# The router of a mixture of experts inside an attention loop: its rows turned with the query's rows, its results in another PSUM bank, eight tiles normalised on ScalarE

### What is the reference?

```python
# x: (16, 128, 128), ctx: (16, 77, 96), float32; 16 heads of 8; 8 experts, two per row
x = x + tanh(g_xattn[0]) * attention0(layernorm(x), ctx)      # first attention
x = x + tanh(g_ffn[0])   * experts(layernorm(x))              # router, 2 of 8 experts
x = x + tanh(g_xattn[1]) * attention1(layernorm(x), ctx, mask)
x = x + tanh(g_ffn[1])   * channel_mix(layernorm(x))

def experts(x):                       # 2048 rows of 128
    probs = softmax(x @ router_w.T)   # 8 columns
    topk_w, sel = top_k(probs, 2)
    h = einsum('td,eid->tei', x, w1)  # 256 + 256 columns per expert
    y = h[..., 256:] * silu(h[..., :256])
    return einsum('tei,ehi,te->th', y, w2, combine(sel, topk_w))
```

### What does the change do?

For quarters 0 and 1 the normalisation goes from VectorE to ScalarE (two tiles at the end of each of slots 7, 8, 11 and 12, with a shift that VectorE makes). TensorE turns these two tiles beside the next tile's xn in bank 0, in slots 8, 9, 12 and 13, and ScalarE evicts all three turned tiles in one copy of 384 columns. The logits and positions go to spare columns of bank 1, where the weighing accumulates, and stand just before the weighing; VectorE copies the logits to SBUF before it takes the top two. Nothing of the router stands before the scores any more. Positions and rows come in slots 12 and 16 (before: 10 and 14), the third join in slot 15 (14), the statistics of tile 11 in slot 15; the third quarter is normalised behind slot 16 (before: in slot 15), and its further steps follow later too. Scatters begin in slot 13 (before: 11) and come as 2, 2, 2, 2, 4, 4 in slots 13 to 18 (before 2, 2, 2, 2, 3, 3, 2 in 11 to 17). The filling matmuls of the loop are placed anew: 12 instead of 14 in slots 8 to 15. The two weights of each row of quarter 1 are worked out in the experts' phase (before: in slot 15).

```diff
-        work = sb("work", [P, 3, 2, D])
-        xn, xnT, qT = (work[:, i] for i in range(3))
+        work = sb("work", [P, 2, 2, D])
+        xn, qT = (work[:, i] for i in range(2))
+
+        turned = sb("turned", [P, 2, 3, D])
+        xnT = turned[:, :, 2]
+        PAIR_SLOTS = {8: 0, 9: 2, 12: 4, 13: 6}
...
-            FILLS = ({1: 2, 8: 2, 10: 3, 12: 6, 14: 3, 16: 4, 17: 4} if layer == 0 else
+            FILLS = ({1: 2, 11: 5, 13: 2, 15: 5, 16: 4, 17: 4} if layer == 0 else
...
+                    turn_rows(pe, t - 1)
                     pe.transpose(xn_ps, xn[:, t % 2, :], ident[:]).then_inc(xnT_done, 1)
...
-                        before_scores(pe, t)
...
+                        before_weigh(pe, t)
...
                 def columns(t):
                     act.wait_ge(xnT_done, t + 1)
-                    act.copy(xnT[:, t % 2, :], xn_ps).then_inc(xnT_ready, 1)
+                    if layer == 0 and t - 1 in PAIR_SLOTS:
+                        act.copy(turned[:, t % 2].rearrange("p i d -> p (i d)"), bank[0][:, 0:3 * P]
+                                 ).then_inc(xnT_ready, 1)
+                    else:
+                        act.copy(xnT[:, t % 2, :], xn_ps).then_inc(xnT_ready, 1)
...
+                    before_divide(dve, t)
...
-                    if stage(t, 3):
-                        statistics(g, u, t)
+                    if layer == 1 and stage(t, 3):
+                        statistics(t - 3)
+                    if layer == 0:
+                        for b in {14: (), 15: (11,), 16: (12, 13)}.get(t, (t - 3,) if stage(t, 3) else ()):
+                            statistics(b)
...
-            SLOTS = ((8, 9, 10), (12, 13, 14))
-            COUNT_SLOT = 15
+            JOIN_SLOTS = (6, 10, 15, 18)
+            TOP_SLOTS, PLACE_SLOTS = (10, 14), (12, 16)
 
...
-            def xT_ps(q):
-                if q < QH:
-                    return scores_ps[:].rearrange("p (g c) -> p g c", g=RG)[:, :, XC:XC + P]
-                return spare(3, 0, 512).rearrange("p (i t) -> p i t", i=4)
+            xT_ps = spare(3, 0, 512).rearrange("p (i t) -> p i t", i=4)
 
             def lg_ps(q):
-                return spare(0, LC, 4 * E) if q < QH else spare(3, 0, 4 * E)
+                return bank[1][:, 2 * P:2 * P + 4 * E] if q < QH else spare(3, 0, 4 * E)
 
             def pos_ps(q):
-                return spare(1, LC, 4 * E) if q < QH else spare(3, 0, 4 * E)
+                return bank[1][:, 3 * P:3 * P + 4 * E] if q < QH else spare(3, 0, 4 * E)
...
-                SCATTERS = {11: ((0, 0), (0, 1)), 12: ((1, 0), (1, 1)), 13: ((2, 0), (2, 1)), 14: ((3, 0), (3, 1)),
-                            15: ((4, 0), (4, 1), (5, 0)), 16: ((5, 1), (6, 0), (6, 1)), 17: ((7, 0), (7, 1))}
+                SCATTERS = {13: ((0, 0), (0, 1)), 14: ((1, 0), (1, 1)), 15: ((2, 0), (2, 1)), 16: ((3, 0), (3, 1)),
+                            17: ((4, 0), (4, 1), (5, 0), (5, 1)), 18: ((6, 0), (6, 1), (7, 0), (7, 1))}
...
-                    if 11 <= t < 18:
+                    if 13 <= t < 17:
                         b, k = Pool.SCATTERS[t][0]
...
-                        Pool.deviations(pool, (t - 6) // 4)
-                    if t == 10:
+                    if t in JOIN_SLOTS:
+                        Pool.deviations(pool, JOIN_SLOTS.index(t))
+                    if t == 12:
                         pool.wait_ge(cleared, 16 * CLEARS)
-                    if 11 <= t < 18:
-                        for b, k in Pool.SCATTERS[t][1:]:
+                    if t >= 13:
+                        for b, k in Pool.SCATTERS[t][1 if t < 17 else 0:]:
                             Pool.scatter(pool, b, k)
...
+                def turn_rows(pe, t):
+                    if t in PAIR_SLOTS:
+                        b = PAIR_SLOTS[t]
+                        pe.wait_ge(xrn_ready, b + 2)
+                        for i in range(2):
+                            pe.transpose(bank[0][:, P * i:P * i + P], xrn[:, b + i, :], ident[:])
+
+                def pair_logits(pe, t):
+                    b = PAIR_SLOTS[t]
+                    pe.wait_ge(att0["xnT_ready"], t + 2)
+                    for i in range(b % 4, b % 4 + 2):
+                        mm = pe.matmul(lg_ps(b // 4)[:, E * i:E * i + E], turned[:, (t + 1) % 2, i % 2, :], router_T[:],
+                                       start=True, stop=True)
+                    if b % 4:
+                        mm.then_inc(lg_done, 1)
...
-                def before_scores(pe, t):
-                    if t == 0:
-                        return
-                    passed = [sum(1 for s in SLOTS if s[k] < t) for k in range(3)]
-                    if passed[0]:
-                        pe.wait_ge(xT_read, passed[0])
-                    if passed[1]:
-                        pe.wait_ge(top_step, TOP * (passed[1] - 1) + 8)
-                    if passed[2]:
-                        pe.wait_ge(pos_read, passed[2])
-                    pieces = (Tensor.transpose_rows, Tensor.logits, Tensor.positions)
-                    for q in range(QH):
-                        for k in range(3):
-                            if SLOTS[q][k] == t:
-                                pe.wait_ge(att0["shifted"], 3 * t)
-                                if (q, k) == (0, 2):
-                                    pe.wait_ge(consts, CONSTS)
-                                pieces[k](pe, q)
-                    if t == COUNT_SLOT:
-                        pe.wait_ge(att0["shifted"], 3 * t)
-                        Tensor.count(pe, 0)
+                def before_weigh(pe, t):
+                    if t in PAIR_SLOTS:
+                        Tensor.pair_logits(pe, t)
+                    if t in TOP_SLOTS:
+                        pe.wait_ge(lg_read, TOP_SLOTS.index(t) + 1)
+                    if t + 1 in PLACE_SLOTS:
+                        if t + 1 == PLACE_SLOTS[0]:
+                            pe.wait_ge(consts, CONSTS)
+                        Tensor.positions(pe, PLACE_SLOTS.index(t + 1))
+                    if t in PLACE_SLOTS:
+                        pe.wait_ge(pos_read, PLACE_SLOTS.index(t) + 1)
...
                 def after_slot(pe, t):
                     if t == B:
-                        pe.wait_ge(att0["shifted"], 3 * B)
+                        Tensor.count(pe, 0)
                         Tensor.transpose_rows(pe, QH)
                     if t == B + 1:
+                        Tensor.logits(pe, QH)
                         Tensor.pack(pe, 0)
-                        Tensor.logits(pe, QH)
-                    if t == B + 2:
-                        Tensor.positions(pe, QH)
 
                 def last_quarter(pe, turn):
                     turn(pe, (4, 5))
+                    Tensor.positions(pe, QH)
...
+                def shifts(dve, q):
+                    tiles = slice(4 * q, 4 * q + 4)
+                    dve.wait_ge(att0["rstd_ready"], RSTD_STEPS * (q + 1))
+                    dve.scalar_tensor_tensor(shift[:, tiles], mv[:, tiles, 0], -1.0, rstd[:, tiles],
+                                             ALU.mult, ALU.mult).then_inc(shift_ready, 1)
...
                 def columns(dve, q):
-                    dve.wait_ge(xT_done, q + 1)
-                    if q < QH:
-                        dve.wait_ge(att0["scored"], 2 * SLOTS[q][0] + 2)
+                    dve.wait_ge(xT_done, q - QH + 1)
+                    dve.wait_ge(lg_done, q)
+                    dve.tensor_copy(xrT[:].rearrange("p (i d) -> p i d", i=4), xT_ps).then_inc(xT_read, 1)
+
+                def read_logits(dve, q):
+                    dve.wait_ge(lg_done, q + 1)
                     if q:
-                        dve.wait_ge(lg_done, q)
-                    dve.tensor_copy(xrT[:].rearrange("p (i d) -> p i d", i=4), xT_ps(q)).then_inc(xT_read, 1)
+                        dve.wait_ge(top_step, TOP * (q - 1) + 8)
+                    dve.tensor_copy(lg_sb[:], lg_ps(q)).then_inc(lg_read, 1)
...
+                def places(dve, q):
+                    dve.wait_ge(pos_done, q + 1)
+                    dve.tensor_tensor(place[:], pos_ps(q).rearrange("p (i e) -> p i e", i=4),
+                                      base_e[:].unsqueeze(1).to_broadcast([P, 4, E]), ALU.add).then_inc(pos_read, 1)
+
                 def rows(dve, q):
                     tiles = slice(4 * q, 4 * q + 4)
-                    dve.wait_ge(pos_done, q + 1)
-                    if q < QH:
-                        dve.wait_ge(att0["scored"], 2 * SLOTS[q][2] + 2)
-                    dve.tensor_tensor(place[:], pos_ps(q).rearrange("p (i e) -> p i e", i=4),
-                                      base_e[:].unsqueeze(1).to_broadcast([P, 4, E]), ALU.add).then_inc(pos_read, 1)
...
+                def before_divide(dve, t):
+                    if t in TOP_SLOTS or t in PLACE_SLOTS:
+                        dve.wait_ge(att0["pv_done"], t - 1)
+                    if t in TOP_SLOTS:
+                        Vector.read_logits(dve, TOP_SLOTS.index(t))
```

(98 more changed lines are left out.)

1 line of the change is left out of this document (removed).

### What does the profiler show before the change?

The page is one execution under the profiler, slowest core; times in us unless marked ns, Lnnn a source line. Parts: engine busy times, 40 slices in busy tenths (PEclk is TensorE's granted clock), DMA queues, the critical chain, the costliest instruction groups (busy, mean ns, idle before and its releaser), DMA issues.

```text
span 331.0 us, 9155 instructions
## 1 busy us (share of the span) xinstructions
PE 298.7 (90%) x3120; PEld 227.6 (69%) x3120; DVE 235.0 (71%) x724; ACT 151.3 (46%) x420; POOL 193.1 (58%) x347
## 2 busy tenths in 40 slices
PE   3999798999999998898899999988999999999873
PEld 3577475776776777886677877755776767778662
DVE  0464587998898898777444547869859588677964
ACT  3542354453342343345455555554663636456421
POOL 8117763563486776377500027777687888995411
PEclk9999999999999999799999999999999999999979
DMA  4790399200000011111223324321000010000022
GB/s 115 195 305 24 129 441 406 102 2 0 3 19 24 18 34 45 57 63 64 79 74 85 87 76 136 99 69 34 13 25 18 18 34 2 0 5 3 0 63 63
DMA packets 27193, 25.06 MB, mean 76 GB/s; under 512 B 5316, under 2 KB 25485, under 8 KB 26637
## 3 DMA queue, kind: packets, MB, share of 16 engines
q1 hardware_dynamic: 25101, 20.28, 18.9%
q0 software_dynamic: 2048, 4.20, 4.3%
HBM read 9.92 MB, written 14.55 MB: 74 GB/s over the span
## 4 chain that ended last, share of the span: by engine, by line
PE 51%; DVE 14%; POOL 11%; issue 7%; ACT 6%; DMA 1%; SPq 0%; DVEq 0%; ACTq 0%; POOLq 0%
PE bank L305 10%; PE scores_ps L322 7%; PE bank L293 5%; POOL back L1556 5%; PE scores_ps L1471 4%; DVE mx L447 3%; DVE pr L487 3%; PE bank L1453 3%; ACT pT L394 2%; PE bank L122 2%; PE bank L283 2%; PE bank L287 2%; PE bank L1455 2%; PE bank L1454 2%; PE bank L1462 2%
## 5 line engine op out<-in xcount | busy, mean ns | idle before, releaser
L394 ACT ACTIVATE pT<-bank 128x512 f32<-128x512 f32 (+1 forms) x96 | 47.1, 530 | 48.4 <-PE bank L293 48.4
L1556 POOL DMA_INDIRECT back<-expert_rows,row_of x32 | 31.2, 976 | 42.8 <-DMA expert_rows<-w_sb 34.3
L447 DVE TENSOR_REDUCE mx<-scores_ps 128x8 f32<-128x616 f32 x64 | 47.8, 789 | 6.1 <-PE scores_ps L322 6.1
L487 DVE TENSOR_TENSOR pr<-scores_ps,mx 128x512 f32<-128x512 f32 (+1 forms) x96 | 49.6, 573 | 0.6
L293 PE MATMUL bank<-ident,pr 128*128 128x128 f32 x320 | 45.7, 276 | 0.2 <-DVE pr L487 0.2
L293 PEld LDWEIGHTS bank<-ident,pr 128*128 128x128 f32 x320 | 36.1, 141 | 7.3 <-issue 6.7
L305 PE MATMUL bank<-pT,ones_bd 128*32 128x128 f32 x768 | 39.0, 273 | 1.2 <-issue 1.2
L305 PE MATMUL bank<-pT,vbd 128*32 128x128 f32 x768 | 39.3, 277 | 0.0
L934 POOL DMA_INDIRECT expert_rows<-xrn,row_of x32 | 31.8, 993 | 8.0 <-issue 7.0
L1505 DVE TENSOR_TENSOR w_sb<-w_sb,bank 128x256 f32<-128x256 f32 x39 | 16.3, 419 | 26.4 <-ACT w_sb L1484 26.4
L322 PE MATMUL scores_ps<-kbd,work 32*128 32x308 f32 x256 | 31.0, 469 | 2.7 <-DVE pr L487 1.7
(11 more groups left out here) (247 smaller groups left out, 646.0 us busy)
## 6 DMA issues: line engine op xcount, KB each, us to landing
expert_rows<-back SPq DMA_DIRECT2D x4, 2048.0 KB, 14.3
w_sb<-expert_rows SPq DMA_DIRECT2D x39, 64.0 KB, 1.8
expert_rows<-w_sb SPq DMA_DIRECT2D x39, 64.0 KB, 1.6
w_sb<-in_L_ffn_w_dram SPq DMA_DIRECT2D x4, 512.0 KB, 6.1
xs<-in_x_dram SPq DMA_DIRECT2D x4, 256.0 KB, 3.8
w_sb<-in_L_ffn_w_dram SPq DMA_DIRECT2D x4, 256.0 KB, 6.6
out_dram<-xs SPq DMA_DIRECT2D x3, 256.0 KB, 2.3
expert_rows<-xrn,row_of POOLq DMA_INDIRECT x32, 2.2
```

The source lines that it names most:

```text
L394: act.activation(pT[:, lo:lo + P * len(chunks)], ps[:, 0:P * len(chunks)], ACT.Exp, scale=SCALE).then_inc(pT_ready, 1)
L447: dve.tensor_reduce(max_parts(v)[1 + half], sc[:, RG // 2 * half:RG // 2 * half + RG // 2], AX.X, ALU.max).then_inc(max_ready, 1)
L487: dve.tensor_tensor(part, ps, m.unsqueeze(3).to_broadcast(list(part.shape)), ALU.subtract).then_inc(shifted, 1)
L1556: pool.indirect_dma_start(back[:, b, k, :], None, xrow, bass.IndirectOffsetOnAxis(ap=row_of[:, b, k:k + 1], axis=0)).then_inc(gathered[b % ...
```

### How fast was the old version?

| | before |
|---|---|
| time, median of three runs | 333.69 us |
| the profiled execution's own time | 332.76 us |
| its span | 331.0 us |
| TensorE matmul busy | 298.7 us (90%) |
| VectorE busy | 235.0 us (71%) |
| ScalarE busy | 151.3 us (46%) |
| GpSimd busy | 193.1 us (58%) |
| chain that ended last: TensorE / VectorE / GpSimd / issue / ScalarE | 51 / 14 / 11 / 7 / 6% |
| 68 to 76 us: TensorE, VectorE busy | 7.81, 7.41 of 8.00 us |
| 122 to 128 us: TensorE, VectorE, GpSimd busy | 5.76, 5.78, 4.83 of 6.00 us |
| 128 to 138 us: TensorE, VectorE busy, granted clock | 8.08, 7.49 of 10.00 us, 0.93 |
| VectorE, the router's small operations (8 to 64 columns) | 0.16 to 0.23 us each |

### Did it help?

The kernel now needs 1.0% less time.

The changed kernel takes 329.88 us, the median of four runs (329.35 to 330.89). The kernel before takes 333.31 us in the same comparison (332.66 to 334.71). The ratio is 0.9895, with a 95% interval from 0.9854 to 0.9936: about 1% faster, by 2.1 to 4.9 us.

A forecast was written before the change was run, and what follows sets the result against it. VectorE and TensorE were taken to bound the kernel together, slot by slot. Of 5.0 us gained in the loop, 2.6 remained by VectorE and 1.9 by the scatters; the smaller, rounded up, gave 333.7 - 2.1 = 331.6 us, range 328.0 to 334.8.

The forecast's parts named there:

- 5.0 us in the loop: From slot 6's to slot 16's weighing: slot 16 ends 5.0 us earlier, 4.5 + 1.4 + 1.5 - 0.8 - 1.6.
- twelve normalisations: Slots 7 to 16: VectorE loses eight to ScalarE and four to behind slot 16, saving 4.5 us.
- The two copies of 512 columns: In the loop: VectorE loses two of three copies of turned rows, 692 ns each, saving 1.4 us.
- The cost of turning and making logits beside the query: Two more transposes before the query and a wider copy lengthen four slots by 0.4 us each, 1.6 us.
- The 1.5 us for vanishing waits: In the loop: waits vanish because the router no longer stands before the scores, an estimated 1.5 us saved.
- 2.4 us taken back behind slot 16 by VectorE: Behind slot 16: second quarter's rows and four more normalisations cost VectorE 0.9 + 1.5 us, leaving 2.6 us gain.
- the scatters are the path that ends last: Behind the loop: GpSimd's last sixteen scatters, with TensorE idling 1.10 us for the load behind them, set the smaller gain.
- the 1.9 forecast: Scatter path's gain: last deviations 7 us earlier, less 5.1 us for four scatters put before the last sixteen.
- The other side: Slots 13 to 18: scatters delay keys, residuals, last statistics; last sixteen end 5 us later, 337.5 us; over 1% slower had 0.14.

### Why was the prediction right, and where its steps were not?

The forecast was 331.6 us in a range of 328.0 to 334.8; 329.88 us were measured, ratio 0.9895 (0.9854 to 0.9936). The direction was right, and the gain 3.4 us where 2.1 had been forecast. The range also held the time of the kernel before. The ratio lies just past 1% faster, which had a chance of 0.35, while within 1% had 0.51; its interval reaches to both sides.

**The main cause.** The gain arises in the ten slots of the first attention in which the router works: from the end of slot 6's weighing to that of slot 16's they went from 60.02 to 55.07 us. The largest part of it comes from the place of the router's TensorE work, which no longer stands between the shift and the scores. TensorE sets the pace of these slots, and its traces account for the 4.95 us: 1.58 us less idle time and 3.37 us less busy time. Of the idle time, 2.1 us had stood right before the router's matmuls, mostly waiting for the shift, and 0.4 stand there now. Of the busy time some 2 us are the same matmuls in less of TensorE's time (the positions of a quarter 1.27 us before the scores, 1.03 before the weighing); that is 3.5 us together. The rest is 1.05 us of fewer filling matmuls and 0.36 us of the router's count, which moved behind the loop. This is read from the traces; no run put the router's TensorE work back by itself, so it is not shown by experiment.

The rival is the work taken off VectorE. With the normalisation of eight tiles given back to it, the slots took 55.55 us, 0.48 more, and the kernel 330.51. With 4.2 us of other work put back on it (two copies, four normalisations, seven small operations), they took 57.07 us, 2.0 more, and the kernel 332.47, 2.6 more: most of the gain in time was gone. But that cost came from the small operations alone, beside the top two in slots 14 and 15, while 3.67 of the 4.95 us lie in slots 7 to 13. So the new place pays only as long as VectorE is not filled up again where the top two stands. That the old chain runs over VectorE's maxima and shift for 20.6% of these slots (some 12 us) is no price, since TensorE worked through most of it.

**The step "5.0 us in the loop".** The sum was right (4.95 us measured) and its terms were not. It counted twelve normalisations as 4.5 us off the path. The eight that went to ScalarE were worth 0.48 us when undone, and 0.1 us (59.93 us in place of 60.02) when ScalarE took them over with the router left in its old place. The third quarter's four did stand on the old chain, for 1.31 us. The two copies of 512 columns, counted as 1.4 us, cost nothing when work of their size was put back. Work taken off an engine counts only where that engine ends last, and busy time does not say where that is. The cost of turning and making logits beside the query was put at 0.4 us in each of four slots; it is 0.77 us, since the logits (0.35 us) stand before the weighing too. The 1.5 us for vanishing waits fit the 1.58 us of TensorE's idle time that went. What the same matmuls save where they now stand, and the fewer fills, had no term. That these errors cancelled was luck.

The old place had its reason in PSUM: the router's results lay in the banks of the scores. The Trainium skill's page "PSUM — Partial Sum Buffer", section "PSUM bank collisions raise a hardware error", says that two engines must not be in the same bank and the same 32 partitions at once, whatever the columns, so software has to order them. The traces agree in what they show: before, TensorE's router work comes after the end of the shift (79.76, then 80.01), and in the changed kernel the copy of the logits comes after the end of the weighing (82.40, then 82.47), which now holds that bank. VectorE stood idle for 0.79 and 1.18 us before the two copies. A wait did not vanish; it moved to where TensorE does not stand behind it.

**The step "2.4 us taken back behind slot 16 by VectorE".** 2.35 us were taken back (21.98 to 24.33 us from slot 16 to the experts' first matmul), but hardly for the reason given. With the router in its old place, ScalarE normalising, and the same program behind slot 16 as before, another profile had 23.69 us there, with the clock at 1.2 GHz from 136 to 140 us, against 21.98 us with a shorter fall. At a like clock the changed kernel loses about 0.6 us; the rest is the clock. These are single profiles, so the split is rough.

**The step "the scatters are the path that ends last".** The load of the tenth block did wait for the scatters in the changed kernel (landed at 157.83, load at 157.99). Before, it stood behind the issue of a store that follows TensorE (ended at 160.91), 0.5 us after the scatters had landed by the same 2.29 us (160.41): TensorE's 1.10 us of idle time were read as a wait for scatters, and were one for the load alone. So the path had slack that the prediction did not see. And its excess now is small: with four scatters left out, and the last sixteen free to start earlier, TensorE went on only 0.32 us earlier. The last scatter itself gained 0.98 us (158.12 to 155.54, less the 1.60 of the setup) and not the 1.9 forecast: the last deviations came 5.95 us earlier and not 7, and from them to the last scatter it is 4.97 us more. TensorE's return to the tenth block gained 2.2 us (3.80 less 1.60), because before it had not been held by the scatters.

**What the prediction lacked.** It had no term for the clock. TensorE stood still for 1.57 us before the tenth block, its clock was 0.62 from 160 to 164 us, and the experts' stretch grew from 75.68 to 77.12 us. With the four scatters left out the wait was 1.11 us, the clock 1.00, the stretch 75.03 us and the time 328.04 us. That the clock has two levels, half and full, is what the Trainium skill says ("TensorE: Matmul & The Clock Gate", section "What's actually happening"); the rows agree, with whole stretches at 0.50 and at 1.00.

**The other side.** That GpSimd's two to four scatters in each slot would hold up keys and residuals did not happen: the last deviations came 5.95 us earlier after the setup's 1.60 us are taken off.

**What stays open.** This pair of profiles leaves the change 1.14 us at the second attention, and the timed medians 3.4 us. Profiles differ by as much through what the change does not touch: the setup (first scores at 34.30 to 35.90 us) and the clock behind the loop. Counted against the profile of the old kernel with ScalarE normalising, whose ten slots are as long as before, the lead at the second attention is 3.1 us (226.75 - 34.56 = 192.19, against 223.35 - 34.30 = 189.05). The exact share of the router's new place stays open too: no run had it in the old place with all else as changed.

### What carries over to other kernels?

Small work of a second pipeline may be better off away from the link by which two nearly full engines hand over to each other, in a bank that one of them leaves anyway; here the whole change brought 4.95 us in ten slots, and by the traces some 3.5 of them go back to the place. Before a saving is booked, ask at which slot its engine ends last: of VectorE's work, some 2 us of normalisations were worth half a microsecond in one place, two copies of 512 columns nothing, and 2.2 us of small operations before the top two their full length. A gain that reaches a load or a scatter ends in a wait, and a wait of TensorE can cost its clock for the microseconds behind it.

### What did the runs show of the hardware?

In seven profiles TensorE waited for the load of the tenth block. After waits of 1.10, 1.11, 1.19 and 1.24 us the granted clock stayed at 1.00; after 1.57, 1.84 and 2.26 us it fell (0.62, 0.66 and 0.57, each in one stretch of 4 us that holds the return or begins just behind it). The experts' stretch was 77.12, 76.50 and 77.45 us with the fall and 75.03 to 76.26 us without it, also where fills took the place of the wait. Between the means (77.0 and 75.6 us) lie 1.4 us, while the shortest of the long waits exceeds the longest of the short ones by only 0.33 us. The length of one wait does not decide it everywhere: behind the loop, with fills in the long wait, the clock fell to 0.60 and 0.55 though TensorE had not stood still for more than 0.70 us at a time.

An indirect scatter of 128 rows took GpSimd 0.96 us where one followed another (up to 1.15 us for the first of a row), and the next followed 0.30 us later, in every run; the last one landed 2.27 to 2.31 us after its start in the three profiles whose chain shows it.
